# A routed feed-forward kernel on one core: routing in five batches of two, two, two, one and one block, row writes in bursts of eight, and a reordered first stage

## The diff under test

Routing steps work on a batch of one or two blocks (8, 8, 8, 4, 4 tiles of 128 tokens) in place of one block. Each vector instruction of the routing covers the tiles of its batch, except `largest` and `mark`, which keep one instruction for each tile. A batch of 8 tiles takes 7 in place of 3 shifted rank matmuls. Within a batch, GpSimd writes 8 rows' transfers, waits for all of them, and then writes the next 8. The lists of SyncE, TensorE, ScalarE and VectorE for the first stage are put in another order; on TensorE only the places of `rank` move, in the new lists `rest_of_weights(3)` comes after `rest(13)`, `store_split(3)` after the table's pad writes, and two tables in place of four are read before the first weights are loaded.

```diff
-BATCHES = BLOCKS
-NB = BT
+BATCH_BLOCKS = [2, 2, 2, 1, 1]
+BATCHES = len(BATCH_BLOCKS)
+FIRST_BLOCK = [sum(BATCH_BLOCKS[:n]) for n in range(BATCHES + 1)]
+BATCH_OF = [k for k, n in enumerate(BATCH_BLOCKS) for _ in range(n)]
+FIRST_TILE = [BT * n for n in FIRST_BLOCK]
+NT = [BT * n for n in BATCH_BLOCKS]
+NB = max(NT)
...
 # SyncE
+            store_shared(0)
+            next_x(0)
             store_split(0)
             load_raw(1)
-            store_shared(0)
-            next_x(0)
+            store_shared(1)
             store_split(1)
             load_raw(2)
-            store_shared(1)
+            store_shared(2)
             store_split(2)
             load_raw(3)
-            store_shared(2)
             store_shared(3)
             store_shared(4)
-            store_split(3)
...
                 sp.dma_start(rows_dram[bass.ds(pad, BANK), :], pad_rows).then_inc(pads_stored, DMA)
-            for i in range(4):
+            store_split(3)
+            for i in range(2):
                 read_table(i)
-            for i in range(2):
                 read_group(i)
...
             load_sid(0)
             load_rows(0)
-            for i in range(1, 3):
+            load_sid(1)
+            load_rows(1)
+            for i in range(2, 4):
+                read_table(i)
                 load_sid(i)
-            load_rows(1)
-            load_sid(3)
...
 # GpSimd, in scatter(k)
-                for n in range(NB):
+                for n in range(FIRST_TILE[k], FIRST_TILE[k + 1]):
+                    if n == FIRST_TILE[k] + BT:
+
+                        pool.wait_ge(rows_scattered, TOP_GROUPS * n * DMA)
                     for which in range(TOP_GROUPS):
...
 # TensorE: rank(0..7) come after project(3), shared_down(2), gate_and_latent(4),
 # shared_down(4), project(7), shared_up(8), shared_down(8), shared_up(10) before;
 # rank(0..4) after project(3), shared_down(3), project(7), shared_down(7), shared_up(11) after
...
             shared_up(11)
+            rank(4)
             count_all()
...
 # ScalarE: round_weights(1), (2), (3) before and after
-            latent_and_scores(2)
-            round_weights(1)
...
             latent_and_scores(4)
-            round_weights(2)
+            round_weights(1)
...
             latent_and_scores(7)
+            round_weights(2)
...
+            relu_shared(11)
+            square_shared(11)
             round_weights(3)
...
 # VectorE, the end of the list before
-            read_rank(7)
-            slot_of_token(7)
-            rest(9)
-            add_shared(4)
-            rest_of_weights(3)
-            tile_table()
-            rest(10)
-            rest(11)
...
 # VectorE, the end of the list after
+            group_scores(4)
+            pick_groups(4)
+            add_shared(4)
+            rest(10)
+            read_rank(4)
+            slot_of_token(4)
+            largest(4)
+            mark(4)
+            combine_weights(4)
+            rest(11)
+            tile_table()
+            roots(4)
+            rest(12)
+            add_shared(5)
+            rest(13)
+            rest_of_weights(3)
```

More of the change, by code:

```diff
@@ L133, in adaln_ffn @@
         res = sb("res", [P, 2, UNIT])
-        payload = sb("payload", [P, BATCHES, NB, ROW])
+        payload = sb("payload", [P, TILES, ROW])
         ident = sb("ident", [P, P])
@@ L144, in adaln_ffn @@
         before = sb("before", [P, GROUPS, GROUPS])
-        scores = sb("scores", [P, SCORES_RING, NB, EXPERTS])
+        scores = sb("scores", [P, SCORES_RING, BT, EXPERTS])
         biased, work, masked, left = (
             rows_sb[:, n // 2, 2 * (n % 2):2 * (n % 2) + 2, :].rearrange("q j l -> q (j l)")
-            .rearrange("q (n e) -> q n e", e=EXPERTS)[:, 0:NB, :] for n in range(4))
-        cw, clamped, root, squared = (s_t[:, 0, n * NB * EXPERTS:(n + 1) * NB * EXPERTS]
+            .rearrange("q (n e) -> q n e", e=EXPERTS) for n in range(4))
+        cw, clamped, root, squared = (s_t[:, n // 2, (n % 2) * NB * EXPERTS:(n % 2 + 1) * NB * EXPERTS]
                                       .rearrange("q (n e) -> q n e", e=EXPERTS) for n in range(4))
@@ L158, in adaln_ffn @@
         total = sb("total", [P, NB])
-        chosen = sb("chosen", [P, BATCHES, NB, GROUPS])
+        chosen = sb("chosen", [P, TILES, GROUPS])
         so_far = sb("so_far", [P, BATCHES, GROUPS])
@@ L162, in adaln_ffn @@
         at = sb("at", [P, 2, NB])
-        slot_idx = sb("slot_idx", [P, BATCHES, 2, NB], i32)
+        slot_idx = sb("slot_idx", [P, 2, TILES], i32)
         counts = sb("counts", [1, GROUPS])
@@ L279, in three, with tiles_of @@
             return ((w_hi, v_hi), (w_lo, v_hi), (w_hi, v_lo))
+        def tiles_of(k):
+            return slice(FIRST_TILE[k], FIRST_TILE[k + 1])
         def scatters(k):
-            return (k + 1) * TOP_GROUPS * NB * DMA
+            return FIRST_TILE[k + 1] * TOP_GROUPS * DMA
         @block.sync
@@ L483, in scatter @@
                 pool.wait_ge(ids_ready, k + 1)
-                pool.wait_ge(lat_copied, k + 1)
+                pool.wait_ge(lat_copied, FIRST_BLOCK[k + 1])
                 pool.wait_ge(s_ready, k + 1)
                 pool.wait_ge(idx_ready, k + 1)
-                for n in range(NB):
+                for n in range(FIRST_TILE[k], FIRST_TILE[k + 1]):
+                    if n == FIRST_TILE[k] + BT:
+                        pool.wait_ge(rows_scattered, TOP_GROUPS * n * DMA)
                     for which in range(TOP_GROUPS):
                         pool.indirect_dma_start(
-                            rows_dram, bass.IndirectOffsetOnAxis(ap=slot_idx[:, k, which, n:n + 1], axis=0),
-                            payload[:, k, n, :], None).then_inc(rows_scattered, DMA)
+                            rows_dram, bass.IndirectOffsetOnAxis(ap=slot_idx[:, which, n:n + 1], axis=0),
+                            payload[:, n, :], None).then_inc(rows_scattered, DMA)
             for k in range(BATCHES):
@@ L579, in rank @@
                 ranks[0] += 1
[L580 to L583, removed]
+                n, f = NT[k], FIRST_TILE[k]
+                pe.matmul(rank_ps[:, 0:n, :], tri[:, :], chosen[:, tiles_of(k), :], start=True, stop=False)
+                for d in range(1, n):
+                    last = pe.matmul(rank_ps[:, d:n, :], ones[:, :], chosen[:, f:f + n - d, :], start=False,
+                                     stop=k == 0 and d == n - 1)
                 if k > 0:
-                    last = pe.matmul(rank_ps[:, :, :], ones[:, :],
-                                     so_far[:, k - 1, :].unsqueeze(1).to_broadcast([P, NB, GROUPS]),
+                    last = pe.matmul(rank_ps[:, 0:n, :], ones[:, :],
+                                     so_far[:, k - 1, :].unsqueeze(1).to_broadcast([P, n, GROUPS]),
                                      start=False, stop=True)
@@ L727, in _ @@
             shared_down(2)
-            rank(1)
             project(5)
             shared_down(3)
+            rank(1)
             gate_and_latent(4)
-            rank(2)
             shared_up(4)
@@ L743, in _ @@
             project(7)
-            rank(4)
+            rank(2)
             shared_down(6)
@@ L925, in _ @@
             latent_and_scores(7)
+            round_weights(2)
             relu_shared(8)
             square_shared(8)
+            relu_shared(9)
+            square_shared(9)
+            relu_shared(10)
+            square_shared(10)
+            relu_shared(11)
+            square_shared(11)
             round_weights(3)
-            for u in range(9, SHARED_UNITS):
+            for u in range(12, SHARED_UNITS):
                 relu_shared(u)
@@ L1010, in per_group, with over_group, scores_of @@
             def per_group(t):
-                return t[:, :, :].rearrange("q n g -> q (n g)")
-            def over_group(t):
-                return per_group(t).unsqueeze(2).to_broadcast([P, NB * GROUPS, GROUP_SIZE])
+                return t.rearrange("q n g -> q (n g)")
+            def over_group(t, k):
+                return per_group(t).unsqueeze(2).to_broadcast([P, NT[k] * GROUPS, GROUP_SIZE])
+            def scores_of(k):
+                f = FIRST_BLOCK[k] % SCORES_RING
+                return scores[:, f:f + BATCH_BLOCKS[k], :, :].rearrange("q b n e -> q (b n) e")
             def group_scores(k):
@@ L1019, in group_scores @@
                     dve.wait_ge(consts_ready, 2)
-                dve.wait_ge(scores_ready, k + 1)
-                step(dve.tensor_tensor(biased[:, :, :], scores[:, k % SCORES_RING, :, :],
-                                       bias_sb[:, :].unsqueeze(1).to_broadcast([P, NB, EXPERTS]), ALU.add))
+                dve.wait_ge(scores_ready, FIRST_BLOCK[k + 1])
+                step(dve.tensor_tensor(biased[:, 0:NT[k], :], scores_of(k),
+                                       bias_sb[:, :].unsqueeze(1).to_broadcast([P, NT[k], EXPERTS]), ALU.add))
@@ L1023, in group_scores @@
                 steps_done()
```

(182 more changed lines are left out.)

30 lines of the change are left out of this document (13 added, 17 removed).

## The program it belongs to

```python
h = einsum('bct,bcd->bdt', x, weights[conditions])   # 4096 tokens of 256
scores = sigmoid(h @ gate_w.T)                       # 32 experts in 4 groups of 8
sb = scores + gate_bias
group_scores = top_k(sb by group, 2).sum(-1)         # keep the 2 best groups of a token
topi = top_k(sb masked to these groups, 8)           # 8 experts of a token
wsel = scores[topi]; wsel = wsel / wsel.sum() * 2.5
cw = zeros(T, 32); cw[token, topi] += wsel
x_lat = h @ fc1_w.T                                  # 128 wide
y_lat = sum_e (relu(x_lat @ w1[e].T)**2 * cw[:, e]) @ w2[e].T
out = x + relu(h @ shared_up.T)**2 @ shared_down.T + y_lat @ fc2_w.T
```

## The kernel as it stood

| | before |
|---|---|
| time, median of 3 | 479.07 us (476.79 to 481.1) |
| profiled execution: time, span | 481.01 us, 479.2 us |
| PE busy | 406.5 us (85%) |
| DVE busy | 326.1 us (68%) |
| ACT busy, POOL busy | 253.4 us, 187.4 us |
| last `count_all` matmul issued | about 167 us |
| row writes by POOL (L489) | 64, from 48.4 to 170.6 us |

### Profiler output for the unedited kernel

How to read it: one execution, slowest core, us unless ns; L and a number is a source line. 1 busy time by engine, 2 the same in 40 slices (tenths; PEclk the granted TensorE clock), 3 DMA queues, 4 the chain that set the end, 5 groups by cost and what they waited for, 6 DMA issues and landing times. The chain is left out here.

```text
span 479.2 us, 7187 instructions
## 1 busy us (share of the span) xinstructions
PE 406.5 (85%) x2267; PEld 355.6 (74%) x2267; DVE 326.1 (68%) x709; ACT 253.4 (53%) x330; POOL 187.4 (39%) x156
## 2 busy tenths in 40 slices
PE   8687967888587649598999999999999999999830
PEld 8677957788567649595888888888888888889730
DVE  0369996899996562327878777887877877777300
ACT  1371531623053025517777877778777787777310
POOL 5010605714366720000145554444465544345542
PEclk9998997999698779979999999999999999999655
DMA  5996545155021284987599999998999889997732
GB/s 175 256 294 253 144 168 183 63 188 185 22 98 58 86 288 129 342 255 257 203 195 220 229 220 222 210 232 224 298 372 312 223 225 252 333 322 175 171 43 33
DMA packets 67403, 97.76 MB, mean 204 GB/s; under 512 B 19423, under 2 KB 48214, under 8 KB 66774
## 3 DMA queue, kind: packets, MB, share of 16 engines
q1 hardware_dynamic: 53362, 81.91, 52.2%
q0 software_dynamic: 13296, 15.08, 19.3%
q10 hardware_dynamic: 708, 0.32, 0.3%
HBM read 94.48 MB, written 30.18 MB: 260 GB/s over the span
## 5 line engine op out<-in xcount | busy, mean ns | idle before, releaser
L510 POOL DMA_INDIRECT out_x<-res,sid_sb x70 | 115.7, 1653 | 186.7 <-ACT res L886 85.1
L983 DVE TENSOR_TENSOR act_lo<-act_full,act_hi 128x1024 fp32r<-128x1024 f32 (+3 forms) x92 | 105.7, 1150 | 25.0 <-ACT act_full L852 17.7
L1242 DVE SCALAR_TENSOR_TENSOR scaled<-h_banks,cond_bd 128x1024 f32<-128x1024 f32 (+3 forms) x76 | 86.5, 1138 | 40.2 <-PE h_banks L669 40.1
L669 PE MATMUL h_banks<-xc_hi,w_ring 128*128 128x512 f32 (+3 forms) x304 | 95.3, 396 | 3.1 <-DMA w_ring<-w_dram 0.9
L489 POOL DMA_INDIRECT rows_dram<-payload,slot_idx x64 | 63.1, 986 | 77.0 <-DVE slot_idx L1142 59.7
L690 PE MATMUL y_banks<-act_hi,w_ring 128*128 128x512 f32 (+3 forms) x304 | 79.4, 384 | 1.6 <-ACT act_hi L850 1.6
L850 ACT ACTIVATE act_hi<-scaled 128x1024 fp32r<-128x1024 f32 (+3 forms) x76 | 75.0, 986 | 2.5 <-PE y_banks L690 1.6
L852 ACT ACTIVATE act_full<-scaled 128x1024 f32<-128x1024 f32 (+3 forms) x76 | 74.7, 983 | 0.0
L627 PE MATMUL y_banks<-small_hi,act_hi 128*128 128x256 f32 x128 | 42.5, 332 | 29.8 <-DVE act_lo L983 16.1
L690 PEld LDWEIGHTS y_banks<-act_hi,w_ring 128*128 128x128 f32 x304 | 56.8, 196 | 12.6 <-issue 1.2
L669 PEld LDWEIGHTS h_banks<-xc_hi,w_ring 128*128 128x128 f32 x304 | 52.0, 193 | 14.9 <-issue 5.1
(11 more groups left out here) (147 smaller groups left out, 668.8 us busy)
## 6 DMA issues: line engine op xcount, KB each, us to landing
w_ring<-w_dram SPq DMA_DIRECT2D x76, 512.0 KB
cond_bd<-s_dram SPq DMA_DIRECT2D x64, 512.0 KB, 5.3
w_dram<-w_ring SPq DMA_DIRECT2D x8, 1024.0 KB, 7.1
x_in<-in_x SPq DMA_DIRECT2D x8, 512.0 KB, 7.0
res<-in_experts_raw SPq DMA_DIRECT2D x4, 1024.0 KB, 9.5
out_x<-x_in SPq DMA_DIRECT2D x8, 512.0 KB, 3.2
rows_sb<-rows_dram SPq DMA_DIRECT2D x16, 256.0 KB, 5.0
rows_dram<-in_pad_rows SPq DMA_DIRECT2D x5, 328.0 KB, 3.7
```

What stands on the lines that cost most here:

```text
L510: pool.indirect_dma_start(out, bass.IndirectOffsetOnAxis(ap=sid_sb[:, i % SID_RING, j, GROUP_SIZE:PER_GROUP], axis=0), res[:, i % 2, j * H ...
L669: last = pe.matmul(h_banks[:, s, m * BANK:m * BANK + SIZE[i]], w, v, start=n == 0, stop=n == 2)
L983: dve.tensor_tensor(lo, full, hi.bitcast(f32), ALU.subtract).then_inc(act_lo_ready, 1)
L1242: dve.scalar_tensor_tensor(pair(scaled, i, u), h, 0.0, scale, ALU.max, ALU.mult).then_inc(scaled_ready, 1)
```

## Timing with the edit

Faster: a run takes 4.8% less time than it did.

The changed kernel takes 455.62 us (median, 451.77 to 457.18) against 477.93 us (475.76 to 481.1) for the kernel before in the same rounds: ratio 0.9516, 95% interval 0.9432 to 0.96. It is faster by 4.8%, and that is almost three times the 8 us that were forecast. Its profiled execution took 457.18 us and has a span of 455.4 us.

What follows compares the result with a forecast made beforehand. VectorE was taken to pace the first stage, with TensorE's work and idle time limiting the gain: 479 - 15 (count and what follows) + 7 (change of stage) = 471 us, 8 times in 10 between 461 and 480.

Steps and rivals of the forecast that it cites:

- VectorE sets the pace of the first stage: First stage: in three stretches of 24 us VectorE was busy 22.15, 22.43 and 21.95 us, more than TensorE in each.
- merging saves about 22 us of VectorE: Routing in the first stage: three merged pairs save 135 vector instructions, each about 163 ns independent of width, about 22 us.
- the whole 22 us cannot come back, so 15 us for the count: Up to the count: TensorE's work stays and it idled 14.9 of 72 us in three stretches, so 15 us come back.
- a us taken from VectorE is worth at most a us at the count: Up to the count: of about 22 us saved on VectorE, not all comes back; 15 us was taken.
- the store of the last expert weights, now late, gives back 7 us: Change of stage: loads need this later store, so TensorE's 5.0 us wait for first scales and numbers grows by 7 us.
- the second stage keeps its length: Second stage: its length should stay, so it adds no term to the sum.
- The rival: First stage and its end: longer blocks delay low parts, only 5 us return, late store costs 12: 486 us; slower 0.14.

## Review

### Why the kernel got faster by 22 us, and where the prediction went wrong

The main cause is VectorE's time. Merging two blocks into one batch of routing steps takes some 16 us (323.8 to 307.4) from an engine that paced the first stage, and that brings the counts, and with them all loads of the second stage, about 24 us forward. With every other part of the change kept, the bursts of GpSimd among them, but the routing of a batch done block by block as before, the kernel took 478.75 us against 479.77 for the kernel before (ratio 0.9954) and the gain was gone. With the old order kept and 18.5 us of VectorE work taken out (most refinement steps of the roots left out), it took 458.96 against 480.65 (0.9537), as much as the whole change (0.9516).

- **That VectorE sets the pace of the first stage: right for the kernel before.** Both runs above show it, from two sides. In the changed kernel it holds less: leaving out all root steps there took 15.6 us from VectorE and gave about 7.8 us.
- **That merging saves about 22 us of VectorE, by a fixed part of about 163 ns in each instruction: right in kind, a third too large, and the total right by luck.** Up to the copy of the counts VectorE's busy time fell from 122.75 to 100.54 us, by 22.2. Of these, 16.5 come from merging (117.02 us with the batches done block by block); the other 5.7 are work that the new order puts behind the count, which the prediction named but gave no price. A step of 256 columns takes 425 ns where 128 take 292, and one of 1024 takes 1221. The Trainium skill has a fixed part as well ("VectorE: DVE Perf Modes", in the section "The TRN2 errata"): from its formula for an fp32 `tensor_tensor` add, (N + 151) / 0.96 ns, an estimate is 291, 424 and 1224 ns for 128, 256 and 1024 columns. The trace agrees.
- **That the whole 22 us cannot come back, so 15 us for the count: this step failed.** The count is the instant at which VectorE copies the counts. The step took TensorE's work up to the count as fixed, and TensorE's idle time in three stretches, 14.9 us of 72, as the bound. The count came 30.0 us earlier. TensorE idled 35.9 us of the 168 before the count, and 9.1 of 138 after the change; more than half of the 35.9 lay outside the three stretches. Idle time gave 26.8 of the 30.0 us, and the other 3.2 came out of TensorE's busy time. Seen from VectorE, the 30.0 us are 22.2 us of busy time and 7.8 us of idle time.
- **That a us taken from VectorE is worth at most a us at the count, as the same step had it: no.** Merging alone took 16.5 us of its busy time and moved the count by 23.7 (161.7 to 138.0); in the old order 18.7 us (122.75 to 104.07) moved it by 20.1. The rows show two reasons. Busy time leaves out the gaps between steps: 24 root steps had 0.8 us of them, and there are 122 steps fewer by merging, so by an estimate up to 4 us. And TensorE runs slower after some waits (below): the same 889 matmuls up to the count kept it busy 135.69 us with the batches done block by block, and 128.88 us with the batches merged.
- **That the store of the last expert weights, now late, gives back 7 us: the mechanism is right and the size near, though no row of before gave the 7.** TensorE's wait grew to 15.5 us (12 were forecast), but not all of that growth is a loss, as TensorE also reached it earlier: the last `relu` of the shared network starts 36.1 us earlier (198.81 to 162.67). The loss is what putting the store back brings: 455.62 to 449.28 us, by the ratios 0.9516 to 0.9365, about 7 us. Net, less was given back: from the copy of the counts to the first square of the second stage it takes 53.1 us, where it took 48.4. SyncE now reads two tables in place of four before the weight loads, and with the store put back these start 5.0 us after the last pad write was issued, where before it was 7.0.
- **That the second stage keeps its length: right,** 264.3 us against 262.8. With 30 in place of 15 the sum of the prediction, 479 - 30 + 7, gives 456 us. The parts as measured are 30.0 us forward, 4.7 back and 1.5 more in the second stage, and they make the 23.8 us between the two spans (479.2 and 455.4 us).
- **The rival, that longer routing blocks hold up low parts that TensorE waits for: no.** TensorE's waits for low parts fell from 16.1 to 3.4 us. A batch of two blocks done block by block does hold them up: 12.1 us in that run.

The new order is worth little by itself, because what it gains before the count (168.0 to 161.7 us) it loses behind it, where the late store lies. With the store put back it is worth more: at nearly the same busy time of VectorE (307.6 and 307.1 us) the old order with its roots cut short took 0.9537 of the time before, and the new order with merged batches and the early store 0.9365. These two save VectorE time in different steps, so how the order and the merged batches work together stays open.

### What to carry to other kernels

Where an engine with a long list of small dependent steps paces a stage, halve the number of steps before reordering them; test it by cutting that engine's work in the old order, which shows what the time is worth at the price of one edited line. Look for the bound of a gain in the waiting engine's idle time over the whole way to the marker that releases the next stage, not in the stretches that look worst, and keep in mind that its busy time can shrink too. After such a gain look at the new wait at the end of the stage: here one store that had been moved late held 7 us.

### What the runs showed of the hardware

**The wait between two steps costs, not the instruction alone.** From start to start, two steps of 128 columns with a wait after each take 0.66 us together, two independent ones with one wait behind the pair 0.53, and one step of 256 columns 0.46. These are root steps of three kernels (start, duration): the changed kernel with each merged instruction put as two halves (a row holds a pair), the changed kernel with its batches done block by block, and the changed kernel itself:

```profile
109.07 0.49 DVE L1155 TENSOR_TENSOR s_t<-s_t 128x128 f32<-128x128 f32 x2
109.59 0.49 DVE L1158 SCALAR_TENSOR_TENSOR s_t<-s_t 128x128 f32<-128x128 f32 x2
```

```profile
119.37 0.29 DVE L1136 TENSOR_TENSOR s_t<-s_t 128x128 f32<-128x128 f32 x1
119.70 0.29 DVE L1138 SCALAR_TENSOR_TENSOR s_t<-s_t 128x128 f32<-128x128 f32 x1
120.03 0.29 DVE L1141 SCALAR_TENSOR_TENSOR s_t<-s_t 128x128 f32<-128x128 f32 x1
```

```profile
51.25 0.43 DVE L1126 TENSOR_TENSOR s_t<-s_t 128x256 f32<-128x256 f32 x1
51.71 0.42 DVE L1128 SCALAR_TENSOR_TENSOR s_t<-s_t 128x256 f32<-128x256 f32 x1
```

The first two kernels both issue 703 vector instructions. They differ in the waits, and in the order of the two halves that goes with them, and that makes 3 points of the ratio (0.9641 against 0.9954).

**A wait of TensorE can cost more than its length.** In the kernel before, the matmuls of a unit behind a wait of 5.85 us start 0.21 us apart; in the changed kernel, without such a wait, 0.12 us apart:

```profile
159.18 0.55 PE L627 MATMUL y_banks<-small_hi,act_hi 128*128 128x256 f32 x1 [5.85 <-DVE act_lo L983]
159.53 0.41 PE L627 MATMUL y_banks<-small_hi,act_lo 128*128 128x256 f32 x1
159.75 0.41 PE L627 MATMUL y_banks<-small_lo,act_hi 128*128 128x256 f32 x1
```

```profile
112.85 0.28 PE L639 MATMUL y_banks<-small_hi,act_lo 128*128 128x256 f32 x1
112.97 0.28 PE L639 MATMUL y_banks<-small_lo,act_hi 128*128 128x256 f32 x1
```

The granted clock shows the same. In the kernel before TensorE was busy 0.89 of 6 us from 120 us on, and in the next 6 us, busy throughout, its clock was at 0.50 of 2.4 GHz, the 1.2 GHz level:

```profile
120.00:126.00 6.00, 0.89 (x4) 0.92 (x5) 5.52 (x21) 0.00 (x0) 0.00 (x0) 0.77 0.00 0
126.00:132.00 6.00, 6.00 (x26) 5.70 (x26) 5.49 (x26) 0.77 (x2) 4.16 (x5) 0.50 0.14 45
```

From 120 to 144 us the clock was 0.78 before, with 7.5 us of idle time, and 1.00 after, with 1.3 us. The Trainium skill ("TensorE: Matmul & The Clock Gate", Part 1) describes the lower clock as the default, which activity lifts, and puts the starts of matmuls of N columns N / 1.2 GHz apart at the lower level; an estimate from that is 213 ns for 256 columns. The rows of before agree with that at 0.21 us.

Not every idle stretch is followed by the lower clock: with all root steps left out of the changed kernel TensorE idled 8.8 us before the count and its clock was 1.00 up to there, while with them it idled 9.1 us and the clock was 0.95.
